# First loads of a ViT block cut into pieces and put in another order

**Profiler page.** The page is one execution under the profiler, slowest core; times in us unless marked ns, Lnnn a source line. Parts: engine busy times, 40 slices in busy tenths (PEclk is TensorE's granted clock), DMA queues, the critical chain, the costliest instruction groups (busy, mean ns, idle before and its releaser), DMA issues.

```text
span 253.8 us, 5248 instructions
## 1 busy us (share of the span) xinstructions
PE 243.0 (96%) x2040; PEld 219.0 (86%) x2040; DVE 163.8 (65%) x385; ACT 148.1 (58%) x296; POOL 85.7 (34%) x92
## 2 busy tenths in 40 slices
PE   2989998999999999999999999999999999999995
PEld 1768876999999999888888989988998899889995
DVE  0359979999897648998738869959224522922421
ACT  2046986987588985668694545444547454745400
POOL 3278633966123416776501100005004990000000
PEclk9999999999999999999999999999999999999999
DMA  7995822124000031260510000002200450000011
GB/s 230 391 305 174 262 94 61 66 88 123 3 3 0 11 119 41 85 203 7 167 39 3 4 0 0 4 0 82 86 0 13 155 165 0 0 3 0 0 45 41
DMA packets 13208, 19.50 MB, mean 77 GB/s; under 512 B 1136, under 2 KB 8448, under 8 KB 13184
## 3 DMA queue, kind: packets, MB, share of 16 engines
q1 hardware_dynamic: 13184, 19.17, 23.3%
HBM read 18.12 MB, written 1.05 MB: 76 GB/s over the span
## 4 chain that ended last, share of the span: by engine, by line
PE 87%; DMA 3%; DVE 3%; SPq 2%; POOL 2%; ACT 1%; issue 1%; POOLq 0%; DVEq 0%; ACTq 0%
PE psum L353 84%; DMA raw<-w 3%; POOL w1l L695 2%; ACT w1h L607 1%; PE psum L392 1%; SPq L306 1%; PE psum L440 1%; PE psum L418 1%; PE psum L414 1%; PE psum L458 1%; DVE nk L764 0%; DVE w1l L872 0%; DVE x2t_l L833 0%; POOL rstd L666 0%; ACT ps L588 0%
## 5 line engine op out<-in xcount | busy, mean ns | idle before, releaser
L617 ACT ACTIVATE hid_h<-psum,keep_sb 128x512 fp32r<-128x512 f32 (+1 forms) x80 | 48.5, 606 | 64.2 <-PE psum L353 59.2
L877 DVE TENSOR_TENSOR hid_l<-hid,hid_h 128x512 fp32r<-128x512 f32 (+1 forms) x80 | 50.0, 637 | 51.1 <-ACT hid L618 50.9
L353 PE MATMUL psum<-w2h,hid_h 128*128 128x256 f32 x256 | 73.3, 286 | 0.0
L353 PE MATMUL psum<-w2h,hid_l 128*128 128x256 f32 x256 | 72.4, 283 | 0.0
L353 PE MATMUL psum<-w2l,hid_h 128*128 128x256 f32 x256 | 72.4, 283 | 0.0
L353 PE MATMUL psum<-x2t_h,w1h 128*128 128x512 f32 (+1 forms) x160 | 57.3, 358 | 1.2 <-DVE x2t_l L833 1.2
L353 PE MATMUL psum<-x2t_l,w1h 128*128 128x512 f32 (+1 forms) x160 | 56.0, 350 | 0.0
L353 PE MATMUL psum<-x2t_h,w1l 128*128 128x512 f32 (+1 forms) x160 | 55.5, 347 | 0.0
L353 PEld LDWEIGHTS psum<-w2h,hid_h 128*128 128x128 f32 x256 | 48.9, 191 | 2.4
L353 PEld LDWEIGHTS psum<-w2l,hid_h 128*128 128x128 f32 x256 | 48.9, 191 | 1.7
L353 PEld LDWEIGHTS psum<-w2h,hid_l 128*128 128x128 f32 x256 | 48.9, 191 | 0.0
(11 more groups left out here) (88 smaller groups left out, 288.1 us busy)
## 6 DMA issues: line engine op xcount, KB each, us to landing
raw<-w SPq DMA_DIRECT2D x48, 256.0 KB, 2.9
xt<-x_t SPq DMA_DIRECT2D x8, 384.0 KB, 5.2
out<-acc SPq DMA_DIRECT2D x8, 128.0 KB, 2.1
wtok_sb<-wtok_t SPq DMA_DIRECT2D x2, 384.0 KB, 4.2
b_sb<-b_rows SPq DMA_DIRECT2D x1, 512.0 KB, 3.9
keep_sb<-keep SPq DMA_DIRECT2D x1, 490.5 KB, 6.2
acc<-setup SPq DMA_DIRECT2D x1, 416.0 KB, 6.2
hid<-setup SPq DMA_DIRECT2D x1, 128.0 KB, 6.1
```

The lines of the kernel that those rows point to most:

```text
L353: return pe.matmul(o, a, b, start=first, stop=last, skip_group_check=not group)
L617: act.activation(hid_h[:, fc, 0:width], ps, ACT.Relu, bias=b1)
L877: dve.tensor_tensor(hid_l[:, fc, 0:width], hid[:, k % HR, 0:width], hid_h[:, fc, 0:width].bitcast(F32), ALU.subtract).then_inc(hidl_ready, 1)
```

**Timings so far.**

| what | value |
|---|---|
| median of 3 runs | 256.09 us |
| profiled execution | 255.61 us, span 253.8 us |
| PE busy | 243.0 us (96% of the span) |
| DVE, ACT, GpSimd busy | 163.8, 148.1, 85.7 us |
| chain that ended last | PE 87%, DMA 3%, DVE 3%, SP's queue 2%, GpSimd 2% |
| loads at the start: tokens of one group | 384 KB, 5.2 us from issue to landing (median) |
| patch weights, in two transfers | 384 KB each, 4.2 us |
| large constants `keep` | 490.5 KB, 6.2 us |
| setup constants, token bias | 416 KB, 6.2 us; 128 KB, 6.1 us |

**Computes.**

```python
# token embedding: p holds the 16x16 patches, 768 numbers each
out = jnp.einsum('bnf,of->bno', p, W) + b + pos_emb
...
h = _L0_tok_ref(x, L0_tok_W, L0_tok_b, L0_tok_pos_emb)
h = h + _L0_attn_ref(_layernorm(h, axis=-1), ...)   # 16 heads of 16, causal over 16 tokens
h = h + _L0_ffn_ref(_layernorm(h, axis=-1), ...)    # 4 experts, 256 -> 1024 -> 256, mixed by a gate
```

**Patch.** The tokens and the patch weights of group 0 are each loaded in three pieces of two chunks, in turn, and the patch products of group 0 wait for their own piece. The tokens of group 1 come right behind. The position table moves out of `keep` into a new array `first`, beside the token bias, and comes in one transfer ahead of the other constants; the rest of `keep`, the value weights and the setup constants follow. The lists of steps of all engines stay as they are.

```diff
-               ("wk", 256), ("bias", 256)):
+               ("wk", 256)):
...
+FIRST = {"pos": (0, 256), "bias": (256, 512)}
+PIECE = KF // 3
...
+        def first_columns(a, b):
+            return hid[:, 1, a:b]
...
-            load_x(0)
-            sp.dma_start(wtok_sb[:, 0:KF // 2, :], wtok[:, 0:KF // 2, :]).then_inc(ld_wtok[0], 16)
-            sp.dma_start(wtok_sb[:, KF // 2:, :], wtok[:, KF // 2:, :]).then_inc(ld_wtok[1], 16)
-            sp.dma_start(keep_sb[:, :], keep).then_inc(ld_keep, 16)
-            sp.dma_start(setup_columns(*SETUP["bias"]), setup[:, slice(*SETUP["bias"])]).then_inc(ld_bias, 16)
+            for i in range(KF // PIECE):
+                cs = slice(i * PIECE, (i + 1) * PIECE)
+                sp.dma_start(xt[:, 0, cs, :], x[0][:, cs, :]).then_inc(ld_piece[i], 16)
+                sp.dma_start(wtok_sb[:, cs, :], wtok[:, cs, :]).then_inc(ld_piece[i], 16)
+            load_x(1)
+            sp.dma_start(first_columns(0, 512), first).then_inc(ld_first, 16)
+            pos_end = KEEP["pos"][1]
+            sp.dma_start(keep_sb[:, pos_end:], keep[:, pos_end:]).then_inc(ld_keep, 16)
             sp.dma_start(value_columns(0, VALUE_W), value).then_inc(ld_setup, 16)
-            sp.dma_start(setup_columns(0, SETUP["bias"][0]), setup[:, 0:SETUP["bias"][0]]).then_inc(ld_setup, 16)
+            sp.dma_start(setup_columns(0, SETUP_W), setup).then_inc(ld_setup, 16)
             for kind, *at in program(SP_ORDER):
-                if kind == "x":
+                if kind == "x" and at[0] > 1:
                     load_x(*at)
...
             def patch(g, c):
+                if g == 0 and c % PIECE == 0:
+                    pe.wait_ge(ld_piece[c // PIECE], 32)
                 if c == 0:
-                    pe.wait_ge(ld_x[g % XR], 16 * (g // XR + 1))
+                    if g:
+                        pe.wait_ge(ld_x[g % XR], 16 * (g // XR + (1 if g % XR else 0)))
...
-                if g == 0 and c % (KF // 2) == 0:
-                    pe.wait_ge(ld_wtok[c // (KF // 2)], 16)
...
             def setup_position():
-                dve.wait_ge(ld_keep, 16)
-                dve.wait_ge(ld_bias, 16)
-                link(dve.tensor_tensor(kp("pos"), kp("pos"), st("bias"), ALU.add))
+                dve.wait_ge(ld_first, 16)
+                link(dve.tensor_tensor(kp("pos"), first_columns(*FIRST["pos"]), first_columns(*FIRST["bias"]), ALU.add))
...
             def setup_weights():
+                dve.wait_ge(ld_keep, 16)
                 dve.wait_ge(setup_pe, 2)
```

More of the change, by code:

```diff
@@ L133, with build @@
 KEEP_W = _at
-def build(nc, x, wtok, setup, value, keep, w1, w2, b2, out):
+def build(nc, x, wtok, first, setup, value, keep, w1, w2, b2, out):
     with ExitStack() as ctx:
@@ L195, in setup_columns @@
         def setup_columns(a, b, rows=P):
-            if a == SETUP["bias"][0]:
-                return hid[0:rows, 1, 0:b - a]
             return acc[0:rows, GROUPS // 2:, :].rearrange("p a b -> p (a b)")[:, a:b]
@@ L227, in keys_t @@
             return side_bank(g)[:, D:2 * D]
-        ld_keep, ld_setup, ld_bias, ld_b2 = sem("ld_keep"), sem("ld_setup"), sem("ld_bias"), sem("ld_b2")
-        ld_wtok = [sem(f"ld_wtok{i}") for i in range(2)]
+        ld_keep, ld_setup, ld_first, ld_b2 = sem("ld_keep"), sem("ld_setup"), sem("ld_first"), sem("ld_b2")
+        ld_piece = [sem(f"ld_piece{i}") for i in range(KF // PIECE)]
         ld_x = [sem(f"ld_x{i}") for i in range(XR)]
@@ L988 @@
     put(setup, SETUP, "wk", rows(np.tile(at["k_norm_w"], H)))
-    put(setup, SETUP, "bias", rows(a["L0_tok_b"]))
+    first = np.zeros((P, 512), f32)
+    put(first, FIRST, "bias", rows(a["L0_tok_b"]))
     keep[:, KEEP["eps"][0]] = HD * RMS_EPS
     keep[:, KEEP["power"][0]] = -0.5
-    put(keep, KEEP, "pos", np.tile(a["L0_tok_pos_emb"].reshape(T, D), (GI, 1)))
+    put(first, FIRST, "pos", np.tile(a["L0_tok_pos_emb"].reshape(T, D), (GI, 1)))
     put(keep, KEEP, "wq", rows(np.tile(at["q_norm_w"], H)))
@@ L1009 @@
     nc = bacc.Bacc("TRN2", target_bir_lowering=False, num_devices=1)
-    arrays = {"x_t": x, "wtok_t": wtok, "setup": setup, "value": value, "keep": keep, "w1": a["L0_ffn_W1"], "w2": a["L0_ffn_W2"],
+    arrays = {"x_t": x, "wtok_t": wtok, "first": first, "setup": setup, "value": value, "keep": keep, "w1": a["L0_ffn_W1"], "w2": a["L0_ffn_W2"],
               "b2_rows": np.ascontiguousarray(b2)}
```

**Predicted.** One DMA queue at about 400 GB/s feeds the start; the 0.96 us later constants are mostly absorbed, weights come 0.1 to 0.3 us later, summing to 0 to 0.6 us later: 256.4 us, range 255.3 to 257.5.

**Outcome.** Run time went up by 0.99%.

The changed kernel takes 258.34 us (257.77 to 259.38, 4 runs) against 256.04 for the kernel before: the ratio is 1.0099, with a 95% interval of 1.0083 to 1.0116 (the two medians alone give 1.0090). By the medians it is slower by 2.3 us. The forecast was 256.4 us with a range of 255.3 to 257.5, so the time lies outside it. The profiled execution of the changed kernel took 258.29 us and has a span of 256.5 us, 2.7 us more than before, and its mean granted clock is 0.993 where it was 1.00.

A forecast was written before the change was run, and what follows sets the result against it.

The forecast's parts named there:

- the early start of PE: First patch product of group 0: needing 384 KB in place of 768 KB, PE starts near 4.0 us instead of 5.01.
- that it would be worth nothing: PE's setup products wait for the last constants, starting near 10.8 us, not 9.85; the early finish becomes a longer wait.
- that wait: PE between group 0's patch products and setup: its early finish becomes a longer wait for the last constants.
- The prediction's sum: Net delay from 18.3 us on: 0 to 0.6 us later, carried to the end nearly whole.
- the lateness of the setup constants: Last constants, now behind group 1's tokens: 384 KB more ahead of them, 0.96 us later.
- the rate: The one DMA queue feeding the start: 410 GB/s, used to turn bytes ahead into time.
- Group 0 ended: End of group 0's patch products on PE: may be done near 7.5 us instead of 9.28.
- the expert weights: Expert weights on the queue: same bytes ahead, three more issues; smaller packets may bring them 0.1 to 0.3 us later.
- The way to the other side: Pieces fill the queue better, weights land up to 1 us sooner, the expert stage moves up; 255.1 us, no separate chance.
- the slack: PE's 1.44 us wait at the second transpose, hanging on GpSimd's power, absorbs most of the 0.96 us.
- The further way to be late: DVE's setup ops, wholly under GpSimd's splits, where one took 1.39 us, may push the second residual past the power.

**Why the prediction was wrong.**

The prediction was 256.4 us, the time 258.34. The main cause of the loss of 2.3 us is that the setup constants land later and leave PE idle after its early start: about 1.3 us of the loss (by the medians) are the half clock that follows, and about 1.0 us is the lateness itself. With four more products on PE ahead of setup and nothing else altered in the changed kernel, the clock stayed at 1.00 in ten of ten executions and the kernel took 257.13 us, a ratio of 1.0038 to the kernel before in place of 1.0099.

Right: the early start of PE. It was put near 4.0 us and came at 3.91. Right as well: that it would be worth nothing, since PE's next work in order, the setup products, hangs on constants now behind more bytes; PE's wait there grew from 0.56 to 2.03 us.

Wrong, and the largest miss: the prediction took that wait as idle time and nothing more. In the profiled execution PE ended group 0 at 10.02 us, went on at 12.04, and from 13.05 to 16.48 its granted clock was 0.50, the lower of its two levels. The setup products, with two chunks of group 1's patch products among them, took 5.06 us instead of 3.46, so 1.60 us more. The prediction's sum had no term for that. The page "TensorE: Matmul & The Clock Gate" of the Trainium skill, in its section "Part 1: The HAM clock gate", gives two states, half rate and full rate, set by how busy PE has been of late. The trace agrees: the stretches read 1.00 and 0.50. In its section "HAM oscillation — how this bites in real kernels" the page has waits for DMA throw PE back to half rate. The trace agrees in kind, with 12 matmuls in the 3.43 us at 0.50 behind such a wait, against 20 between 13.05 and 16.48 us before the change, at 1.00. It differs in length: the page's example has waits of 3 to 5 us, and here 2.03 us were enough.

Wrong in size: the lateness of the setup constants. It was put at 0.96 us, for 384 KB more ahead of them at 410 GB/s; it was 2.19 us. The order is worth a little more than was thought, 1.20 us: with the tokens of group 1 back behind the constants, the setup products started at 10.84 instead of 12.04. The rest is the pieces: without them, but with group 1 ahead, the setup products started at 11.06, 0.98 us sooner than with them. From 2 to 5 us the queue moved 268 GB/s instead of 341, from 7 to 8.7 us 314 instead of 376, with its engines nearly as busy (0.95 against 0.97 and 1.01); with the pieces alone on the kernel before it moved 251 from 2 to 5 us, at 0.86. The step that failed here is the rate, taken from a stretch of large transfers and used for small ones. Group 0 ended at 10.02 us, not near 7.5: PE waited 0.47 us for a later piece, and above all its twelve matmuls took 5.64 us instead of 4.27. The first four took 2.08 us, as four did at 0.50 (2.03), where four take 1.03 at full rate; so PE was slow at its start, though the granted clock reads 1.00 there. The section "Rules for kernel authors" of the page "DMA: Bandwidth & Descriptors" of the Trainium skill advises to coalesce small transfers. The trace agrees in direction, with these rates for transfers of 128 and 256 KB in place of 384 KB.

Wrong in size: the expert weights were to come 0.1 to 0.3 us later, and their first split started 1.24 us later (14.61 instead of 13.37). The way to the other side, that the pieces fill the queue better and the weights land sooner, went the opposite way.

Right: the slack and what becomes of a delay behind it. The second transpose had waited for GpSimd's power, so a delay on the way to it was to be absorbed up to that wait and then carry to the end nearly whole. The second residual came 3.91 us later, the power after it 2.67, since before the change the power had waited 1.24 us for GpSimd's splits; PE's wait at the transpose, from which the slack was read, was 1.44. Behind it the second transpose came 2.67 us later and the span grew by 2.7. The same holds in the profiles of all six variants that were run: the transpose was 0.74 to 1.66 us later than before and the span longer by 0.7 to 1.7. The further way to be late that the prediction named was right too: under GpSimd's splits DVE's two last setup operations took up to 1.36 and 1.51 us in these variants, where the smaller one took 0.29 before the change, beginning together with the first split. In the changed kernel itself that added only 0.12 us.

So the sum with its sizes measured, in us: 2.19 for the constants, 1.60 for the clock, 0.12 more on DVE, less 1.24 of slack, makes 2.67 at the second transpose.

What the pieces and the order each cost: with group 0 loaded in whole transfers and PE kept at work by two added products the kernel took 256.33 us (ratio 1.0016, 0.9995 to 1.0037), level with before; with the pieces kept and group 1 put back, PE again kept at work, 256.92 us (1.0045, 1.0028 to 1.0062). The intervals overlap, but without added products the executions that kept the clock point the same way: 255.56 to 256.13 us with whole transfers, 256.59 to 257.14 with the pieces. So the pieces are most probably what is left of the loss when the clock is kept. The early place of group 1 costs nothing measurable by itself once the clock is kept (1.0038 with it, 1.0045 without), but it lengthens PE's wait ahead of setup: 2.03 us in the profiled execution of the whole change, 0.71 with group 1 put back. The clock fell in all four executions of the whole change, in six of nine with group 1 put back, in five of ten with whole transfers, in six of eight with the pieces alone, in none of 26 with products added ahead of setup, and in none of 28 of the kernel before; four executions are too few to say by how much the longer wait makes the fall surer.

**What to carry to other kernels.**

An earlier start of an engine is worth nothing when its next step in order waits for something else, and on PE it can cost: count the idle time between the early work and what follows, and look at the granted clock a few microseconds behind it. For the very first matmuls look at their pace instead, since the clock column can read 1.00 there while they run at half of it. When loads are cut into pieces to start sooner, everything behind them in the queue pays for the lower rate; read that rate from the first microseconds, not from the stretch where large transfers run. When a kernel's executions spread over more than a microsecond, list them by mean granted clock before averaging.

**What the runs showed of the hardware that was not expected.**

A wait of about a microsecond can be enough for the clock to fall, and the same program has both outcomes. In the profiled execution with group 0 in whole transfers PE waited 0.90 us ahead of setup and the clock then fell; the same program kept it in half of its executions, whose waits were not recorded. With 0.56 us of wait in its profile, the kernel before kept the clock in all of 28 executions, with a mean of 0.998 or more. With four added products ahead of setup PE still waited 0.95 us in the profiled execution, but had been at work at the full rate until then, and the clock held in all ten. Whether the length of the wait or the work ahead of it decides in a given execution, the runs don't show. The section "Part 1: The HAM clock gate" of the Trainium skill's page "TensorE: Matmul & The Clock Gate" calls the moment at which the rate rises variable from run to run. The traces agree: the twelve matmuls of group 0 took 4.27 us before the change and, again without a gap, 5.10 with group 0 in whole transfers. That the fall varies for the same reason is not shown.

The low clock comes and lasts after work is back: PE ran for 1.01 us at a granted clock of 1.00 before it fell, and it came back after 3.43 us of steady work. One such stretch makes 3.43 x 0.5 / 256.5 = 0.7% of the span, which is the mean clock of 0.993 that many of the disturbed executions show; those at 0.986 or 0.987 lost twice as much, which would be two such stretches, though none of them was profiled.
